# A state-space block on one core: two kinds of PSUM evacuation on ScalarE put later in a hand-written order

## The chip, the cores and the metric

One of the cores of a Trainium2 chip runs the whole program. The metric is the device time in microseconds (us) of one execution. The program's work is spread over TensorE (PE, its weight loads are PEld), VectorE (DVE), ScalarE (ACT), GpSimd (POOL) and the DMA queue of SyncE (SP).

## The reference, cut to what matters

For 16 batches of 512 tokens with 512 features, in float32:

```python
xn = layernorm(x)
x1, z = split(W_in @ xn)                    # 1024 channels each
u  = silu(conv4(x1) + conv_b)               # four taps along the tokens
dt_r, B, C = split(W_x @ u)                 # 32, 16, 16 rows
delta = softplus(W_dt @ dt_r + dt_bias)
for each of the 16 states n, along the tokens t:
    h[n,t] = h[n,t-1] * exp(delta*A[n]) + delta*u*B[n,t]
y   = sum_n h[n]*C[n] + D*u
s   = ((y * silu(z)) @ H) @ W_out.T
out = x + s * silu(xn @ sum_of_factors / sqrt(8) + bias)
```

(The kernel multiplies by silu(z) after H is folded into W_out; that is so before and after the change.)

## The kernel before, in words

The 1024 channels are eight tiles of 128 partitions with the 512 tokens along the free dimension. Two tiles make a pair, and the 16 states of a pair are 16 **steps**: four groups of 16 steps make a batch (64 steps), 16 batches make 1024 steps. One step k does, for both tiles of its pair: `decay` on ScalarE (L511, exp of delta times A into one of three PSUM banks `src`), `times_b` on GpSimd (L658, the driving term `dbu`, three buffers), the scan along the tokens on VectorE (L731), the product with C, and the sum over states on TensorE (L331, transposes that accumulate in the banks `yt`). Steps whose number in the group is 1, 4, 7, 10 or 13 are **pooled**: there GpSimd does the product with C (L670), in the others VectorE (L744).

Everything else of a batch (layernorm, projections, convolution, softplus, gate, output) is spread among the steps. The order of each engine's queue is written out by hand: every engine walks through the same list of times, 16 parts to a step (`slot`, L126), and issues what is due at a time. So a time such as 8.9 is a place in a queue and not a moment: engines meet only at semaphores, and one that waits holds up all behind it in its own queue. Within a step, `decay` for the next step stands at parts 2 and 10 of ScalarE's queue, the scans at parts 0 and 4 of VectorE's (0 and 6 in pooled steps), its products with C at 8 and 12. A decay waits until its `src` bank is free, three decays back (L515 to L521): for an ordinary step until its product with C is done, for a pooled step until its scan is.

The parts that the change touches:

- **The x half.** For each tile four matmuls (L375) fill the bank `pf`, at `x_at` (L58) and each 0.25 after it. ScalarE evacuates it with the last tap's weight and the bias (L570, at `x_at` + 1.3), VectorE adds the other three taps from the same bank (L782, at `taps_at`, L67). In the steady state a group holds two such tiles: at 0.65 and 8.9 in groups 0 and 1 of a batch, at 0.65 and 9.25 in group 2, at 4.7 and 8.9 in group 3. This holds for the tiles of batches 2 to 15, thus 14 times; the tiles of batches 0 and 1 have other times.
- **The same bank `pf`** also takes delta's matmuls (L400, at 7.7 and 8.4), which ScalarE evacuates twice (L585, L592). A matmul into `pf` waits for the taps of the last x tile and for the L592 of the last delta tile (L369 to L371, L396 to L399).
- **The transposed sums.** After a group's last step ScalarE copies `yt` to `yts` (L620, at 1.1 and 1.2 of the next group). TensorE then puts D times u into the freed bank (L413, at 1.6 and 1.65), and after that the sums of the new group accumulate. It transposes `yts` back into `px` (L451, at 2.2 and 3), and VectorE multiplies with the gate (L796, 1.15 later). The second transposition into `px` waits for the first product.
- **ScalarE's table windows.** Twice a group, at 5.25 and 14.25, ScalarE loads another table, does its silu work (L545, L552, L558) and loads the first table again (L648, L651).

Of the kernel before, what the change touches and what calls it, by code (L numbers as in the profile page):

```python
# [39 lines left out]
LN_SET, SILU_SET = "natural_log_exp_and_others", "silu_and_others"  # L40


WINDOWS = (5.25, 14.25)
FIRST_WINDOW = 2.25


def norm_at(b, j):

    return (-96 if b == 0 else -24 - PERIOD if b == 1 else 38.5 - 2 * PERIOD) + .5 * j

NORM_LOAD = (-8.5, -8.5, -5.6, -5.9)
NORM_STAT = (-5, -5.1, -3.9, -4)
NORM_APPLY = (-1.4, -1.3, .1, .3)


def x_at(b, i):  # L58

    if b == 0:  # L60
        return -88 + 8 * i
    if b == 1:
        return (.65, 8.9, 10.7, 16.65, 24.9, 26.7, 32.65, 40.47)[i] - PERIOD
    return (-6 + (i + 1) // 2) * NS + (4.7 if i == 1 else .65 if i % 2 else 9.25 if i == 0 else 8.9)


def taps_at(b, i):  # L67
    if b == 0:
        return x_at(b, i) + 2.5
    if b == 1 and i in (1, 4, 7):  # L70
        return x_at(b, i) + 1.5
    return (x_at(b, i) // NS) * NS + (5.6 if x_at(b, i) % NS < 4 else 6.4 if x_at(b, i) % NS < 6 else 14.6)


def x_silu_at(b, i):
# [41 lines left out]


def y_back_at(i):
    return (i // PAIR + 1) * NS + (2.2, 3)[i % PAIR]  # L120


BEGIN, END = -112, PERIOD + NS
# [43 lines left out]
def program(nc, x, w_in, w_x, w_dt, w_out, a_log, conv_w, chan, factors, bias, consts, bc_dram, out):  # L167
    ctx = ExitStack()
    with ctx:
# [160 lines left out]
        def _(e):  # L330
# [31 lines left out]
            def front(b, now):  # L362
                for i in range(DT):
                    for k in range(KT):
                        if now == slot(x_at(b, i) + .25 * k):
                            if k == 0:
                                if i == 0:
                                    e.wait_ge(n_xnt.sem, n_xnt.upto(b, TT))
                                if b > 0:  # L369
                                    e.wait_ge(n_tap.sem, (TAPS - 1) * begun["x"])  # L370
                                    e.wait_ge(n_abs.sem, begun["dt"])  # L371
                                elif i >= 3:
                                    e.wait_ge(n_tap.sem, n_tap.upto(b, (TAPS - 1) * (i - 2)))
                                e.wait_ge(n_wx[i % 2].sem, n_wx[i % 2].upto(b, i // 2 + 1))
                            mm = e.matmul(x_bank(b, i)[:, :], w_xt[i % 2][:, k, :], xnt[b % 2][:, k, :],  # L375
                                          start=k == 0, stop=k == KT - 1)
                            if k == KT - 1:
                                mm.then_inc(n_in.sem, 1)
                                begun["x"] += 1
                for i in range(DT):  # L380
                    if now == slot(XP + .4 * (i // 2)):
                        if i == 0:
                            e.wait_ge(n_sz.sem, begun["z"])
                            e.wait_ge(n_tap.sem, n_tap.upto(b, (TAPS - 1) * DT))
                            if b == 0:
                                e.wait_ge(n_xnt.sem, n_xnt.upto(1, TT))
                        e.wait_ge(n_u.sem, n_u.upto(b, i + 1))

                        h = i % 2 * NX
                        mm = e.matmul(pb[h:h + NX, :], wx_sb[:, i, :], ug[:, ring(b, i), :],  # L390
                                      start=i < 2, stop=i >= DT - 2)
                        if i == DT - 1:
                            mm.then_inc(n_xproj.sem, 1)
                for i in range(DT):
                    if now == slot(dt_at(i)):
                        e.wait_ge(n_tap.sem, (TAPS - 1) * begun["x"])  # L396
                        if i == 0:
                            e.wait_ge(n_xdbl.sem, n_xdbl.upto(b, 1))
                        e.wait_ge(n_abs.sem, begun["dt"])  # L399
                        e.matmul(pf[:, :], wdt_sb[0:RANK, i * P:(i + 1) * P], xdbl[0:RANK, :],  # L400
                                 start=True, stop=True).then_inc(n_dt.sem, 1)
                        begun["dt"] += 1

            def back(b, now):
                for i in range(DT):
                    t, p = i // PAIR, i % PAIR

                    if now == slot(t * NS + (1.6, 1.65)[p]):
                        e.wait_ge(n_du.sem, n_du.upto(b, i + 1))
                        if b > 0 or t > 0:  # L410
                            e.wait_ge(n_yts.sem, n_yts.upto(b, i - 1))
                        for j in range(TT):
                            mm = e.matmul(yt[p][:, j, :], du[:, p, j * P:(j + 1) * P], ident[:, :], is_transpose=True,  # L413
                                          start=j == 0, stop=False, skip_group_check=True)
                        mm.then_inc(n_dua.sem, 1)
                for i in range(DT):
                    for k in range(KT):
                        if now == slot(z_at(b, i) + .35 * k):
                            if k == 0:
                                if b == 0 and i == 0:  # L420
                                    e.wait_ge(n_xnt.sem, n_xnt.upto(1, TT))
                                elif b == 0 and i == 2:
                                    e.wait_ge(n_sz.sem, n_sz.upto(0, 1))
                                elif b == 0 and i == 3:
                                    e.wait_ge(n_sz.sem, n_sz.upto(0, 2))
                                elif i > 1 or b == 0 and i > 3:
                                    e.wait_ge(n_sz.sem, n_sz.upto(b, i))
                                elif i == 0:

                                    e.wait_ge(n_sz.sem, n_sz.upto(b, i))  # L430
                                    if b + 1 < BATCH:
                                        e.wait_ge(n_xnt.sem, n_xnt.upto(b + 1, TT))
                                elif b > 0:
                                    e.wait_ge(n_xdbl.sem, n_xdbl.upto(b, 1))
                                e.wait_ge(n_wz[i % 2].sem, n_wz[i % 2].upto(b, i // 2 + 1))
                            mm = e.matmul(z_bank(b, i)[:, :], w_zt[i % 2][:, k, :], xnt[b % 2][:, k, :],  # L436
                                          start=k == 0, stop=k == KT - 1)
                            if k == KT - 1:
                                mm.then_inc(n_z.sem, 1)
                                begun["z"] += 1  # L440
# [33 lines left out]
                                mm.then_inc(n_ffn.sem, 1)  # L474
                for j in range(TT):
                    for i in range(DT):
                        if now == slot(out_at(j) + .38 * i):
                            if i == 0:
                                if final(b):
                                    e.wait_ge(n_g.sem, n_g.upto(b, DT))  # L480
# [11 lines left out]
            e.wait_ge(p_ident, 16)  # L492
            for now in TIMES:
                step, part = divmod(now, PARTS)
                if part in (12, 14) and 0 <= step - 1 < STEPS and not pooled(step - 1):
                    accumulate(step - 1, part // 2 - 6)
                if part in (1, 3) and 0 <= step - 3 < STEPS and pooled(step - 3):
                    accumulate(step - 3, part // 2)
                if now == slot(x_at(0, 0) - 1.5):

                    e.wait_ge(p_wout, 2 * 16)
# [8 lines left out]
        def _(e):  # L510
# [48 lines left out]

            def front(b, now):  # L560
                for i in range(DT):
                    if now == slot(x_at(b, i) + 1.3):
                        e.wait_ge(n_in.sem, n_in.upto(b, i + 1))
                        if b == 1 and i == 0:
                            e.wait_ge(p_fadd, FACTORS - 1)
# [11 lines left out]
                    e.copy(sp[1][0:NX, :], pb[NX:2 * NX, :]).then_inc(n_half.sem, 1)  # L577
                for i in range(DT):
                    t = sp[i % 2]
                    if now == slot(dt_at(i) + .4):  # L580
                        e.wait_ge(n_dt.sem, n_dt.upto(b, i + 1))
                        if b * DT + i >= 4:
                            e.wait_ge(n_decay, (b * PERIOD + i // PAIR * NS - NS) * PAIR)
# [5 lines left out]
                        elif i >= 6 and b + 2 < BATCH:  # L589
# [1 line left out]
                            e.wait_ge(n_xturn.sem, n_xturn.upto(b + 2, 2))  # L591
                        e.activation(t[:, :], pf[:, :], ACT.Abs, bias=ch[:, 1, i:i + 1],  # L592
                                     scale=1.0).then_inc(n_abs.sem, 1)
                    if now == slot(dt_at(i) + .9):
                        e.wait_ge(n_abs.sem, n_abs.upto(b, i + 1))
                        e.activation(t[:, :], t[:, :], ACT.Exp, scale=-1.0).then_inc(n_exp.sem, 1)
                    if now == slot(dt_at(i) + 1.4):
# [3 lines left out]
            def back(b, now):  # L601
                for i in range(DT):
                    t, p = i // PAIR, i % PAIR
                    if now == slot(t * NS + (-5.6, -5.1)[p]):
# [5 lines left out]
                        elif t == 0 and b == 0:  # L610
                            e.wait_ge(n_xturn.sem, n_xturn.upto(1, TT))
                        e.activation(du[:, p, :], ug[:, ring(b, i), :], ACT.Identity, bias=0.0,
                                     scale=ch[:, 2, i:i + 1]).then_inc(n_du.sem, 1)
                    if now == slot((t + 1) * NS + (1.1, 1.2)[p]):
                        done = b * PERIOD + (t + 1) * NS
                        e.wait_ge(n_accd, dves(done))
                        e.wait_ge(n_accp, pools(done))
# [15 lines left out]
            for now in TIMES:  # L633
                step, part = divmod(now, PARTS)
                if now == slot(x_at(0, 0) - 1.25):
                    for i in range(DT):
                        e.wait_ge(p_h, i + 1)
                        e.copy(fold_b[i], src[i % 3][:, :]).then_inc(p_hcopy, 1)
                if part in (2, 10) and 0 <= step + 1 < STEPS:
                    decay(step + 1, part // 8)  # L640
                due(now, norm, front, back)
                if now < slot(XP):
                    silu(0, now, 0)
# [13 lines left out]
        def _(e):  # L657
# [61 lines left out]
            for now in TIMES:  # L719
                step, part = divmod(now, PARTS)  # L720
                if now == slot(x_at(0, 0) + 3):
                    fold()
                if part == 0 and 0 <= step + 2 < STEPS:
                    times_b(step + 2)
                if part == 8 and 0 <= step - 1 < STEPS and pooled(step - 1):
                    times_c(step - 1)
                due(now, norm, front, back)

        @block.vector
# [220 lines left out]
```

## Time and profile before

| | us |
|---|---|
| median of 3 runs (4114.7 to 4115.45) | 4114.87 |
| the profiled execution | 4114.08 |
| span of its trace | 4112.0 |
| busy: DVE | 3616.9 (88%) |
| busy: POOL | 3571.7 (87%) |
| busy: PE | 3331.8 (81%) |
| busy: ACT | 2459.4 (60%) |

The shares are of the span. The mean granted clock of TensorE was 0.864 of full speed. The views used below are the waits (who waited for whom), the groups of instructions by line, the timeline of one engine (start, length, engine, line, operation; in brackets the idle time before it and what ended it) and tables by stretch of time. Lengths in a timeline of merged instructions are from the first start to the last end.

### The profile page before, as it was taken

What the parts mean: (1) busy time and instruction counts of PE and PEld (TensorE: products, weight loads), DVE (VectorE), ACT (ScalarE), POOL (GpSimd) and SP (SyncE); (2) the same over time, 40 slices, a digit from 0 to 9 for tenths busy, and PEclk for the clock granted to TensorE, in tenths of its full rate; (3) what the DMA queues carried; (4) which work ended last, traced back from release to release, by engine and by line L of the source; (5) the groups of instructions that cost most, each with busy time, mean ns of one, the idle gap of its engine ahead of it and who ended that gap; (6) DMA issues with size and microseconds to landing.
All of it is one profiled execution on the core that took longest, in us unless ns stands there. A gap on an engine that the chain in (4) does not pass through costs nothing.

```text
span 4112.0 us, 45522 instructions
## 1 busy us (share of the span) xinstructions
PE 3331.8 (81%) x13840; PEld 1974.4 (48%) x13840; DVE 3616.9 (88%) x4264; ACT 2459.4 (60%) x3680; POOL 3571.7 (87%) x1708
## 2 busy tenths in 40 slices
PE   5777788788887888888887887888878888787877
PEld 2444445444454544545444454444545455454544
DVE  4879889889899998989899898898999889899996
ACT  3556666666666665656655666665666666666653
POOL 3878989889898988979889898888989889899996
PEclk8888888888888888888988888988888888888887
DMA  4444545555455554555555455554555545554553
GB/s 168 154 134 162 170 152 175 159 164 172 151 174 165 160 175 154 173 159 168 167 163 175 149 177 162 160 177 149 172 167 164 173 153 177 155 171 156 171 173 113
DMA packets 362932, 669.54 MB, mean 163 GB/s; under 512 B 40864, under 2 KB 41248, under 8 KB 361408
## 3 DMA queue, kind: packets, MB, share of 16 engines
q1 hardware_dynamic: 362688, 666.63, 51.0%
q8 instruction: 111, 1.82, 0.2%
q14 instruction: 133, 1.09, 0.1%
HBM read 648.64 MB, written 17.83 MB: 162 GB/s over the span
## 4 chain that ended last, share of the span: by engine, by line
PE 39%; DVE 29%; issue 23%; ACT 6%; POOL 2%; DMA 1%; SPq 0%; DVEq 0%; POOLq 0%; ACTq 0%
DVE src L742 13%; PE pf L375 10%; PE px L487 8%; DVE chd L751 7%; PE yt L340 7%; PE pb L436 5%; DVE hp L742 4%; PE pf L400 3%; DVE ug L782 3%; PE pb L390 2%; ACT src L523 1%; POOL dbu L667 1%; PE px L451 1%; ACT sp L592 1%; DVE ug L796 1%
## 5 line engine op out<-in xcount | busy, mean ns | idle before, releaser
L667 POOL TENSOR_TENSOR dbu<-ug,b_rep 128x1024 f32<-128x1024 f32 x1024 | 2406.0, 2358 | 371.3 <-DVE hp L742 236.0
L523 ACT ACTIVATE src<-delta,a_sb 128x512 f32<-128x512 f32 x2048 | 1377.6, 687 | 994.4 <-DVE chd L751 835.4
L742 DVE TENSOR_TENSOR_SCAN src<-src,dbu 128x512 f32<-128x512 f32 x1408 | 1660.9, 1212 | 264.4 <-ACT src L523 258.1
L340 PEld LDWEIGHTS yt<-ident,chd 128*128 128x128 f32 x5632 | 718.0, 153 | 550.4 <-issue 314.3
L340 PE MATMUL yt<-ident,chd 128*128 128x128 f32 x5632 | 844.0, 295 | 148.6 <-DVE chd L751 148.6
L751 DVE TENSOR_TENSOR chd<-src,c_rep 128x512 f32<-128x512 f32 x1408 | 903.2, 674 | 0.0
L742 DVE TENSOR_TENSOR_SCAN hp<-src,dbu 128x512 f32<-128x512 f32 x640 | 750.1, 1204 | 7.0 <-ACT src L523 6.9
L674 POOL TENSOR_TENSOR hp<-hp,c_rep 128x1024 f32<-128x1024 f32 x320 | 754.5, 2358 | 0.0
L375 PE MATMUL pf<-xnt,w_xt 128*128 128x512 f32 x984 | 631.8, 781 | 123.3 <-issue 89.9
L436 PE MATMUL pb<-xnt,w_zt 128*128 128x512 f32 x1008 | 553.4, 656 | 26.7 <-DVE xdbl L789 21.0
L487 PE MATMUL px<-wc_sb,ug 128*128 128x512 f32 x992 | 473.7, 597 | 0.8 <-DVE ug L796 0.8
L340 PE MATMUL yt<-ident,hp 128*128 128x128 f32 x2560 | 382.3, 299 | 111.4 <-POOL hp L674 111.3
L340 PEld LDWEIGHTS yt<-ident,hp 128*128 128x128 f32 x2560 | 329.6, 154 | 219.5 <-POOL hp L674 128.7
L375 PEld LDWEIGHTS pf<-xnt,w_xt 128*128 128x128 f32 x984 | 233.6, 255 | 400.3 <-issue 397.3
L782 DVE SCALAR_TENSOR_TENSOR ug<-pf,cw,ug 128x511 f32<-128x511 f32 x369 | 273.0, 740 | 94.2 <-ACT ug L570 80.5
L451 PE MATMUL px<-ident,yts 128*128 128x128 f32 x512 | 94.5, 316 | 219.7 <-DVE ug L796 219.0
L570 ACT ACTIVATE ug<-pf,ch,cw 128x512 f32<-128x512 f32 x123 | 95.8, 779 | 267.3 <-PE pf L375 267.3
L487 PEld LDWEIGHTS px<-wc_sb,ug 128*128 128x128 f32 x992 | 175.6, 192 | 153.1 <-issue 152.1
L436 PEld LDWEIGHTS pb<-xnt,w_zt 128*128 128x128 f32 x1008 | 181.0, 211 | 122.6 <-issue 82.4
L471 PE MATMUL px<-f_sb,xnt 128*128 128x512 f32 x512 | 231.3, 592 | 0.0
L690 POOL TENSOR_TENSOR delta<-delta,sp 128x512 f32<-128x512 f32 x128 | 165.9, 1297 | 58.8 <-ACT sp L599 58.8
L451 PEld LDWEIGHTS px<-ident,yts 128*128 128x128 f32 x512 | 67.3, 162 | 242.5 <-issue 241.6
(81 smaller groups left out, 2413.9 us busy)
## 6 DMA issues: line engine op xcount, KB each, us to landing
b_rep<-bc_dram SPq DMA_DIRECT2D x1024, 256.0 KB, 3.5
c_rep<-bc_dram SPq DMA_DIRECT2D x1024, 256.0 KB, 3.7
w_xt<-in_w_in SPq DMA_DIRECT2D x128, 256.0 KB, 4.0
w_zt<-in_w_in SPq DMA_DIRECT2D x128, 256.0 KB, 4.1
side<-in_x SPq DMA_DIRECT2D x64, 256.0 KB, 3.8
out<-side SPq DMA_DIRECT2D x64, 256.0 KB, 3.8
sp<-in_x SPq DMA_DIRECT2D x32, 256.0 KB, 4.2
du<-in_x SPq DMA_DIRECT2D x32, 256.0 KB, 3.3
```

The source lines that it names most:

```text
L340: mm = e.matmul(yt[i][:, j, :], data[:, m % 3, i, j * P:(j + 1) * P], ident[:, :], is_transpose=True, start=False, stop=k % NS == NS - 1 a ...
L375: mm = e.matmul(x_bank(b, i)[:, :], w_xt[i % 2][:, k, :], xnt[b % 2][:, k, :], start=k == 0, stop=k == KT - 1)
L436: mm = e.matmul(z_bank(b, i)[:, :], w_zt[i % 2][:, k, :], xnt[b % 2][:, k, :], start=k == 0, stop=k == KT - 1)
L451: mm = e.transpose(px[:, j * P:(j + 1) * P], yts[:, i % PAIR, j, :], ident[:, :])
L471: mm = e.matmul(px[:, :], xnt[b % 2][:, k, j * P:(j + 1) * P], f_sb[:, k, :], start=False, stop=k == KT - 1, skip_group_check=True)
L487: mm = e.matmul(out_bank(b, j)[:, :], ug[:, ring(b, i), j * P:(j + 1) * P], wc_sb[:, i, :], start=i == 0, stop=i == DT - 1)
L523: e.activation(src[q % 3][:, :], delta[:, tile % 4, :], ACT.Exp, bias=0.0, scale=a).then_inc(n_decay, 1)
L667: e.tensor_tensor(dbu[:, k % 3, :, :], ug[:, s:s + PAIR, :], b_rep[k % 3][:, None, :].broadcast_to([P, PAIR, TOK]), ALU.mult).then_inc(n_d ...
L674: e.tensor_tensor(hp[:, m % 3, :, :], hp[:, m % 3, :, :], c_rep[k % 4][:, None, :].broadcast_to([P, PAIR, TOK]), ALU.mult).then_inc(n_cp, 1)
L742: e.tensor_tensor_scan(to, src[q % 3][:, :], dbu[:, k % 3, i, :], 0.0, ALU.mult, ALU.add).then_inc(n_scan, 1)
L751: e.tensor_tensor(chd[:, m % 3, i, :], src[q % 3][:, :], c_rep[k % 4][:, :], ALU.mult).then_inc(n_cd, 1)
L782: e.scalar_tensor_tensor(out=ug[:, s, k:TOK], in0=x_bank(b, i)[:, 0:TOK - k], scalar=w, in1=ug[:, s, k:TOK], op0=ALU.mult, op1=ALU.add).th ...
```

## The change

The evacuation of the x half goes from 1.3 to 2.05 after `x_at`, the copies of the transposed sums from 1.1 and 1.2 to 2.1 and 2.17. The taps go from 5.6, 6.4 and 14.6 to 6.72, 7.15 and 14.72 (three taps, 0.15 apart), D times u from 1.6 and 1.65 to 1.91 and 1.98. The sums of ordinary steps in TensorE's queue go from parts 28 and 30 after their step's start to parts 33 and 35. The other rewritten conditions (decay, the products with B and C, the pooled sums) give the same parts as before, and numbers such as .5 written as 0.5 change nothing.

```diff
+ACC_DVE, ACC_POOL = 2.07, 3.07
+DECAY = 0.88
+TIMES_B, TIMES_C = 2.0, 1.5
...
 def taps_at(b, i):
...
-    return (x_at(b, i) // NS) * NS + (5.6 if x_at(b, i) % NS < 4 else 6.4 if x_at(b, i) % NS < 6 else 14.6)
+    return (x_at(b, i) // NS) * NS + (6.72 if x_at(b, i) % NS < 4 else 7.15 if x_at(b, i) % NS < 6 else 14.72)
...
-                    if now == slot(t * NS + (1.6, 1.65)[p]):
+                    if now == slot(t * NS + (1.91, 1.98)[p]):
                         e.wait_ge(n_du.sem, n_du.upto(b, i + 1))
...
-                if part in (12, 14) and 0 <= step - 1 < STEPS and not pooled(step - 1):
-                    accumulate(step - 1, part // 2 - 6)
-                if part in (1, 3) and 0 <= step - 3 < STEPS and pooled(step - 3):
-                    accumulate(step - 3, part // 2)
+                for i in range(PAIR):
+                    k, at = divmod(now - slot(ACC_DVE + .125 * i), PARTS)
+                    if at == 0 and 0 <= k < STEPS and not pooled(k):
+                        accumulate(k, i)
+                    k, at = divmod(now - slot(ACC_POOL + .125 * i), PARTS)
+                    if at == 0 and 0 <= k < STEPS and pooled(k):
+                        accumulate(k, i)
...
-                    if now == slot(x_at(b, i) + 1.3):
+                    if now == slot(x_at(b, i) + 2.05):
                         e.wait_ge(n_in.sem, n_in.upto(b, i + 1))
...
-                    if now == slot((t + 1) * NS + (1.1, 1.2)[p]):
+                    if now == slot((t + 1) * NS + (2.1, 2.17)[p]):
                         done = b * PERIOD + (t + 1) * NS
```

## Rows read from the trace of the kernel before

**Rows 1.** The waits, whole span: us in total, times, longest.

```profile
ACT ug L570 <- PE pf L375: 267.3, 104, 10.3
DVE src L742 <- ACT src L523: 258.1, 131, 7.3
```

**Rows 2.** One batch: length, busy of PE, PEld, DVE, ACT, POOL; clock, DMA.

```profile
2783.05:3032.22 249.17, 206.21 (x864) 122.13 (x865) 224.70 (x267) 152.78 (x230) 221.08 (x105) 0.87 0.53 165
```

**Rows 3.** Timeline of DVE: the five long stalls of this batch.

```profile
2792.91 1.23 DVE L742 TENSOR_TENSOR_SCAN src<-src,dbu 128x512 f32<-128x512 f32 x1 [5.49 <-ACT src L523]
...
2838.59 0.75 DVE L782 SCALAR_TENSOR_TENSOR ug<-pf,cw,ug 128x511 f32<-128x511 f32 x1 [3.24 <-ACT ug L570]
...
2857.55 1.23 DVE L742 TENSOR_TENSOR_SCAN src<-src,dbu 128x512 f32<-128x512 f32 x1 [2.46 <-ACT src L523]
...
2914.77 1.23 DVE L742 TENSOR_TENSOR_SCAN src<-src,dbu 128x512 f32<-128x512 f32 x1 [2.11 <-ACT src L523]
...
2976.10 1.23 DVE L742 TENSOR_TENSOR_SCAN src<-src,dbu 128x512 f32<-128x512 f32 x1 [4.22 <-ACT src L523]
```

**Rows 4.** Timeline of ACT: evacuations of the x tiles at 4.7 and 8.9.

```profile
2837.78 0.78 ACT L570 ACTIVATE ug<-pf,ch,cw 128x512 f32<-128x512 f32 x1 [3.69 <-PE pf L375]
...
2974.10 0.78 ACT L570 ACTIVATE ug<-pf,ch,cw 128x512 f32<-128x512 f32 x1 [3.49 <-PE pf L375]
```

**Rows 5.** Groups by line, whole span: busy us, mean ns of one, idle before.

```profile
L742 DVE TENSOR_TENSOR_SCAN src<-src,dbu 128x512 f32<-128x512 f32 x1408 | 1660.9, 1212 | 264.4 <-ACT src L523 258.1 <-POOL dbu L667 6.1
L751 DVE TENSOR_TENSOR chd<-src,c_rep 128x512 f32<-128x512 f32 x1408 | 903.2, 674 | 0.0
```

**Rows 6.** Timeline of PE: the x tile at 9.25.

```profile
2783.05 3.75 PE L375 MATMUL pf<-xnt,w_xt 128*128 128x512 f32 x4 [2.40 <-ACT sp L592]
2786.60 1.06 PE L340 MATMUL yt<-ident,chd 128*128 128x128 f32 x4
...
2789.16 0.60 PE L340 MATMUL yt<-ident,chd 128*128 128x128 f32 x4
...
2790.46 1.02 PE L375 MATMUL pf<-xnt,w_xt 128*128 128x512 f32 x2
```

**Rows 7.** Timelines, PE and DVE, group 3: last output matmuls, their product.

```profile
2842.76 1.02 PE L487 MATMUL px<-wc_sb,ug 128*128 128x512 f32 x2
...
2845.32 0.67 DVE L803 TENSOR_TENSOR gf<-px,gf 128x512 f32<-128x512 f32 x1
```

**Rows 8.** Timelines, ACT and DVE: decays behind a table window, groups 1, 2.

```profile
2954.46 1.30 ACT L523 ACTIVATE src<-delta,a_sb 128x512 f32<-128x512 f32 x2
...
3018.82 1.30 ACT L523 ACTIVATE src<-delta,a_sb 128x512 f32<-128x512 f32 x2
...
2955.19 1.23 DVE L742 TENSOR_TENSOR_SCAN src<-src,dbu 128x512 f32<-128x512 f32 x1 [0.66 <-ACT src L523]
```

**Rows 9.** Timelines of DVE and PE in group 0: last taps, first delta matmul.

```profile
2894.59 1.59 DVE L782 SCALAR_TENSOR_TENSOR ug<-pf,cw,ug 128x510 f32<-128x510 f32 x2
...
2901.94 1.12 PE L400 MATMUL pf<-xdbl,wdt_sb 32*128 32x512 f32 x2
```

**Rows 10.** Timelines, PE and DVE: D times u, projection, transposition back, gate.

```profile
2814.22 2.19 PE L413 MATMUL yt<-ident,du 128*128 128x128 f32 x8 [2.79 <-ACT yts L620]
...
2817.19 1.98 PE L390 MATMUL pb<-ug,wx_sb 128*64 128x512 f32 x4
...
2940.01 0.60 PE L451 MATMUL px<-ident,yts 128*128 128x128 f32 x4
...
2943.11 0.67 DVE L796 TENSOR_TENSOR ug<-px,sz 128x512 f32<-128x512 f32 x1
```

**Rows 11.** Timeline of PE: the sum that waits for GpSimd's last pooled product.

```profile
2872.69 1.97 PE L340 MATMUL yt<-ident,hp 128*128 128x128 f32 x8 [2.27 <-POOL hp L674]
```

**Rows 12.** PE, gate to delta, groups 0, 1: length, busy, clock, DMA.

```profile
2886.70:2901.94 15.24, 15.23 (x68) 1.00 0.59 195
2943.92:2961.94 18.02, 18.02 (x68) 0.84 0.62 197
```

More of the change, by code:

```diff
@@ L47, in norm_at @@
 def norm_at(b, j):
-    return (-96 if b == 0 else -24 - PERIOD if b == 1 else 38.5 - 2 * PERIOD) + .5 * j
+    return (-96 if b == 0 else -24 - PERIOD if b == 1 else 38.5 - 2 * PERIOD) + 0.5 * j
 NORM_LOAD = (-8.5, -8.5, -5.6, -5.9)
-NORM_STAT = (-5, -5.1, -3.9, -4)
-NORM_APPLY = (-1.4, -1.3, .1, .3)
+NORM_STAT = (-5.0, -5.1, -3.9, -4.0)
+NORM_APPLY = (-1.4, -1.3, 0.1, 0.3)
 def x_at(b, i):
@@ L63, in x_at @@
         return (.65, 8.9, 10.7, 16.65, 24.9, 26.7, 32.65, 40.47)[i] - PERIOD
-    return (-6 + (i + 1) // 2) * NS + (4.7 if i == 1 else .65 if i % 2 else 9.25 if i == 0 else 8.9)
+    return (-6 + (i + 1) // 2) * NS + (4.7 if i == 1 else 0.65 if i % 2 else 9.25 if i == 0 else 8.9)
 def taps_at(b, i):
@@ L119, in y_back_at @@
 def y_back_at(i):
-    return (i // PAIR + 1) * NS + (2.2, 3)[i % PAIR]
+    return (i // PAIR + 1) * NS + (2.2, 3.0)[i % PAIR]
 BEGIN, END = -112, PERIOD + NS
@@ L364, in front @@
                     for k in range(KT):
-                        if now == slot(x_at(b, i) + .25 * k):
+                        if now == slot(x_at(b, i) + 0.25 * k):
                             if k == 0:
@@ L380, in front @@
                 for i in range(DT):
-                    if now == slot(XP + .4 * (i // 2)):
+                    if now == slot(XP + 0.4 * (i // 2)):
                         if i == 0:
@@ L417, in back @@
                     for k in range(KT):
-                        if now == slot(z_at(b, i) + .35 * k):
+                        if now == slot(z_at(b, i) + 0.35 * k):
                             if k == 0:
@@ L476, in back @@
                     for i in range(DT):
-                        if now == slot(out_at(j) + .38 * i):
+                        if now == slot(out_at(j) + 0.38 * i):
                             if i == 0:
@@ L579, in front @@
                     t = sp[i % 2]
-                    if now == slot(dt_at(i) + .4):
+                    if now == slot(dt_at(i) + 0.4):
                         e.wait_ge(n_dt.sem, n_dt.upto(b, i + 1))
@@ L593, in front @@
                                      scale=1.0).then_inc(n_abs.sem, 1)
-                    if now == slot(dt_at(i) + .9):
+                    if now == slot(dt_at(i) + 0.9):
                         e.wait_ge(n_abs.sem, n_abs.upto(b, i + 1))
@@ L638, in _ @@
                         e.copy(fold_b[i], src[i % 3][:, :]).then_inc(p_hcopy, 1)
-                if part in (2, 10) and 0 <= step + 1 < STEPS:
-                    decay(step + 1, part // 8)
+                for i in range(PAIR):
+                    k, at = divmod(now + slot(DECAY) - 8 * i, PARTS)
+                    if at == 0 and 0 <= k < STEPS:
+                        decay(k, i)
                 due(now, norm, front, back)
@@ L722, in _ @@
                     fold()
[L723 to L726, printed above, removed]
+                k, at = divmod(now + slot(TIMES_B), PARTS)
+                if at == 0 and 0 <= k < STEPS:
+                    times_b(k)
+                k, at = divmod(now - slot(TIMES_C), PARTS)
+                if at == 0 and 0 <= k < STEPS and pooled(k):
+                    times_c(k)
                 due(now, norm, front, back)
```

## The prediction

> **What bounds the kernel now.** I read the waits first. Two totals nearly agree: ScalarE waits 267 us for the x matmuls ahead of their evacuation, and VectorE's scans wait 258 us for ScalarE's decays [rows 1]. The table by stretch comes next. One steady batch takes 249.17 us, VectorE is busy for 224.70 of it, GpSimd for 221.08 and TensorE for 206.21 [rows 2]. So no engine is full, two are near it, and what can be won is VectorE's 24 us of idle time in a batch. The timeline of VectorE says where these lie: 5.49, 3.24, 2.46, 2.11 and 4.22 us, 17.5 in all [rows 3], called S1 to S5 below. They stand in group 2 (tile at 9.25), group 3 (4.7, then 8.9), group 0 (8.9) and group 1 (8.9). The last engine named is ScalarE each time, but the timeline of ScalarE shows it sitting before an x evacuation that waits for TensorE [rows 4], with a decay queued behind it whose bank has long been free. The loop is: x matmuls late, evacuation waits, next decay waits behind it, scan waits.
>
> **The change: decays past the evacuation.** No instruction is added or removed. ScalarE's evacuation moves 0.75 step. Counted in slots, the decays at parts 2 and 10 go ahead of it as follows: tiles at 0.65, 4.7 and 9.25 get two more decays ahead, tiles at 8.9 one. With one more, VectorE can do a scan and two products before it needs the decay behind the evacuation: 1.21 + 2 x 0.67 = 2.56 us [rows 5], of which I take 2.4, since queued instructions overlap slightly at their ends. With two more, another scan fits: 3.6.
>
> - S1: 3.6 us of cover. Also, the sums of ordinary steps now stand 5 parts later in TensorE's queue, so those of step 8 (1.06 and 0.60 us) no longer lie between the first and last matmul of this tile, which ends 1.3 earlier than 2791.48 [rows 6]; the bounds are 0 and 1.66. I take 4.8 of 5.49.
> - S2: the taps, not a scan, wait here. They move behind both products of step 6 and the first scan of step 7, 2.4 us of work, and the evacuation, bound by TensorE, stays at 2837.78 [rows 4]. Won: 2.4 of 3.24.
> - That is partly given back at once. VectorE would reach the output product 2.4 earlier than 2845.32, at 2842.9, but the output matmuls end at 2843.8 [rows 7]. Lost: 0.9 (bounds 0 and 2.4).
> - S3: 2.4 of 2.46 covered.
> - S4: all 2.1.
> - S5: the earlier scan ended at 2976.10 - 4.22 = 2971.88. Cover lasts to 2974.3; the evacuation runs at 2974.10 for 0.78 [rows 4] and the decay behind it (0.7) ends at 2975.5. Before, that scan would have begun at 2976.10 + 2.4. Won: 2.9 of 4.22.
> - The tiles at 0.65 cause none of the five stalls; I count nothing.
>
> **The change: the taps.** They are three instructions of 0.75 us [rows 3], unchanged in number. At the tiles at 0.65 they filled time in which ScalarE was in its table window: in group 1 the decays come back at 2954.46 and the scan waited only 0.66 because the taps lay ahead of it [rows 8]. Now the taps come after, and this stall grows by up to their 2.2 us. Group 2 has the same shape (decays back at 3018.82 [rows 8]). What is late next is the matmul of delta, which TensorE reaches by its own path, and S5 and S1, which that path sets; so I put 0.3 for group 1, 0 for group 2, 0.6 for group 0, where the window is shorter (bounds 0 and 2.2 each).
>
> The taps also hold the bank `pf` longer. In group 0 the last one ended at 2894.59 + 1.59 = 2896.2 and delta's matmul began at 2901.94 [rows 9], 5.7 us of slack. The taps slip by three scans and two products, less what they overlap: 4.5 to 5.0. About 1 us of slack is left, so the cost is zero unless VectorE falls a further microsecond behind. The Trainium skill (PSUM — Partial Sum Buffer, section Summary: rules for kernel authors) says to evacuate promptly, which speaks against this change: by that rule delta's matmul would be late. The row's slack is why I do not follow it, and its case is the third rival.
>
> **The change: transposed sums and D times u.** The copies now follow decays that need step 17's scans, where they had followed ones that need step 16's products: the first copy is one product and one scan later (1.9 us), the second two scans (2.4). In group 3 TensorE already waited 2.79 for them, and now four matmuls of the x projection (1.98) go ahead of D times u [rows 10], so 0.4 is exposed at most; VectorE's other wait there (x projection) I leave as it is. In the other groups the transposition back ended at 2940.6 and the gate's product, its first reader, ran at 2943.11 [rows 10]: 2.5 us against a shift of 2.4. I take 0.5 per batch in all (bounds 0 and 1.5). Behind the waiting copy on ScalarE stand the decays of step 3, needed about 3.5 us later. The later sums in TensorE's queue free `chd` later, three ordinary steps ahead of need: nothing. The queues of GpSimd and SyncE are not moved, their DMAs neither.
>
> **Sum per batch.** 4.8 + 2.4 + 2.4 + 2.1 + 2.9 = 14.6 won; 0.9 + 0.3 + 0.6 + 0.5 = 2.3 given back; net 12.3. The pattern holds for the x tiles of batches 2 to 15, 14 times: 172 us. The tiles of batches 0 and 1 have other times, and some of their taps stand close behind the evacuation; I count nothing there. The profiled execution took 4114.1 (0.8 below the median of the runs): 4114.1 - 172 + 0.8 = 3943 us.
>
> **Rivals.**
> 1. *Half is handed back by GpSimd and TensorE.* GpSimd has only 28 us of idle time in a batch [rows 2] and gains less than VectorE where it was busy through a stall; TensorE waited 2.27 us for its last pooled product before it could finish a group's sums [rows 11]. If that product comes relatively later, copies, D times u and gate follow, and VectorE stalls at the gate instead. For: the 2.5 us of slack there is used up by the shift alone. Against: VectorE waited for GpSimd nowhere in the five stalls. At 1.7 us in three groups: 5.1 x 14 = 71 back, 4014 us.
> 2. *TensorE runs faster too.* The same 68 instructions from gate to delta took 15.24 us at a granted clock of 1.00 in group 0, but 18.02 at 0.84 in group 1 [rows 12], a mix of the levels 2.4 and 1.2 GHz, after an idle wait in both cases. If denser work keeps the clock up, that 2.8 and a like part of the x tile, together 4, go as well: 4 x 14 = 56, 3887 us. The Trainium skill (TensorE: Matmul & The Clock Gate, section HAM oscillation — how this bites in real kernels) says that waits make the clock fall again and again; by that rule fewer waits give this rival, though group 0 kept 1.00 after a wait.
> 3. *Slower: the bank `pf`.* VectorE falls over 1 us behind before the taps, delta's matmul waits for them, and with it delta's evacuations, the x tile at 8.9, its evacuation and the next scans. The place is the wait at L396. If all 4.5 us of the slip land in each of four groups, 18 a batch against 14.6 - 2.3 won: 5.7 x 14 = 80 slower, 4195 us. It decides when the average loss passes 3.1 a group. For: slack of only 1. Against: TensorE's way to delta starts at the gate, so it waits for VectorE there anyway.
> 4. *No effect.* The decays moved ahead find no free bank, and ScalarE waits there instead: 4115. Against: S4's and S5's decays ran right after the evacuation, their banks freed by scans that had ended.
>
> **How the numbers follow.** Forecast 0.55, rivals 0.20, 0.14, 0.07, 0.04 in order. The range must reach rivals 1 and 2 and their neighbours: 3875 to 4045. Faster by over 0.2% (8 us, about what a measurement of this kernel can tell from no change): 0.89; same 0.04; slower 0.07.
>
> **What would show it.** Right: ScalarE's wait ahead of L570 falls from 267 us to below 60; S1 to S5 shrink to 0.7, 0.8, 0, 0 and 1.3; a new stall of about 2 us stands behind the window at 5.25 in groups 1 and 2; a batch takes 237 us. Wrong: the gate's product (L796) waiting for L451 in every group (rival 1), L400 waiting for L782 (rival 3), the clock of group 1's stretch near 1.00 (rival 2), decays waiting where the evacuation waited (rival 4).

## The result and the profile after

The changed kernel took 3917.86 us (median of 4 runs, 3917.12 to 3921.15), the kernel before 4114.78 beside it. The ratio is 0.9523, 95% interval 0.9507 to 0.954. The forecast was 3943 in a range of 3875 to 4045; so 197 us went where 172 were expected.

In this kernel's numbering the scan is L756 (was L742), the decay L533 (L523), the x evacuation L580 (L570), the taps L796 (L782), delta's matmul L407 (L400) and its first evacuation L595, the copies L630 (L620), the sums L347 (L340), the transposition back L458 (L451), the gate L810 (L796) and the output product L817 (L803).

The page's busy line and, of the chain that ended last, the shares by engine:

```profile
PE 3212.8 (82%) x13840; PEld 1949.1 (50%) x13840; DVE 3611.9 (92%) x4264; ACT 2461.1 (63%) x3680; POOL 3565.6 (91%) x1708
...
POOL 29%; issue 22%; DVE 21%; PE 17%; ACT 7%; DMA 4%; SPq 0%; DVEq 0%; POOLq 0%; ACTq 0%
```

Busy times stayed as they were, except TensorE's: 3331.8 became 3212.8 with the same instructions, because it ran more of them at the higher clock (mean granted 0.896 in place of 0.864). VectorE and GpSimd are now busy for 92% and 91% of the span, and GpSimd leads the chain.

The waits over the whole span (us in total, times, longest), to be set beside [rows 1]:

```profile
PE yt L347 <- POOL hp L686: 251.4, 71, 5.8
POOL dbu L679 <- DVE hp L756: 170.8, 95, 6.8
...
DVE src L756 <- ACT src L533: 112.2, 120, 6.5
PE px L458 <- DVE ug L810: 104.1, 59, 3.4
...
ACT yts L630 <- PE yt L347: 89.8, 46, 4.3
...
ACT ug L580 <- PE pf L382: 75.8, 60, 5.2
```

ScalarE's wait ahead of the x evacuation fell from 267.3 to 75.8 and the scans' wait for decays from 258.1 to 112.2. In their place stands a chain that was smaller before: TensorE waits for GpSimd's pooled products (251 us in its matmul queue, 111 before), and the copies on ScalarE wait for the sums behind them (89.8, 16.5 before). In the timeline below VectorE waits for GpSimd itself for 0.19 us only.

The table by stretch for three batches in a row, for [rows 2] (each from a scan to the same scan of the next batch), and TensorE's way from gate to delta in groups 0 and 1 of the second of them, for [rows 12]:

```profile
2398.74:2632.46 233.72, 195.13 (x872) 118.55 (x871) 224.07 (x267) 152.86 (x230) 220.68 (x106) 0.93 0.56 176
2632.46:2867.41 234.95, 197.51 (x865) 120.67 (x864) 224.39 (x267) 152.74 (x230) 220.71 (x106) 0.91 0.55 175
2867.41:3105.30 237.89, 201.79 (x858) 121.88 (x857) 224.61 (x267) 152.85 (x230) 220.61 (x106) 0.89 0.57 173
```
```profile
2741.58:2756.81 15.23, 15.23 (x68) 1.00 0.58 188
2797.48:2812.72 15.24, 15.24 (x69) 1.00 0.58 179
```

Where the steady batches (2 to 13) took 249.2 us each before, three lengths now repeat. Their mean is 235.5 (the forecast was 237), and 13.7 x 14 = 191 us is nearly the whole gain; the rest lies in the first batches and the last. VectorE's idle time in the batch of 234.95 is 234.95 - 224.39 = 10.6 us, over all steady batches 11.2, where it was 24.5. Group 1's way from gate to delta lost the 2.8 us by which it had been longer than group 0's, in every steady batch; group 0's took 16.9 us, at a clock of 0.90, in one batch of three.

The timeline of VectorE with the stalls that answer to [rows 3] and those that are new:

```profile
2696.87 1.60 DVE L796 SCALAR_TENSOR_TENSOR ug<-pf,cw,ug 128x511 f32<-128x511 f32 x2 [0.94 <-ACT ug L580]
2702.10 0.69 DVE L817 TENSOR_TENSOR gf<-px,gf 128x512 f32<-128x512 f32 x1 [0.72 <-PE px L494]
...
2740.74 0.69 DVE L810 TENSOR_TENSOR ug<-px,sz 128x512 f32<-128x512 f32 x1 [0.26 <-PE px L458]
...
2750.66 1.23 DVE L756 TENSOR_TENSOR_SCAN src<-src,dbu 128x512 f32<-128x512 f32 x1 [0.64 <-ACT src L533]
...
2770.84 2.35 DVE L756 TENSOR_TENSOR_SCAN src<-src,dbu 128x512 f32<-128x512 f32 x2 [0.47 <-ACT src L533]
...
2806.56 1.23 DVE L756 TENSOR_TENSOR_SCAN src<-src,dbu 128x512 f32<-128x512 f32 x1 [0.64 <-ACT src L533]
...
2832.14 2.34 DVE L756 TENSOR_TENSOR_SCAN src<-src,dbu 128x512 f32<-128x512 f32 x2 [0.19 <-POOL dbu L679]
...
2867.41 1.23 DVE L756 TENSOR_TENSOR_SCAN src<-src,dbu 128x512 f32<-128x512 f32 x1 [2.06 <-ACT src L533]
...
2891.37 1.23 DVE L756 TENSOR_TENSOR_SCAN src<-src,dbu 128x512 f32<-128x512 f32 x1 [0.90 <-ACT src L533]
```

S1 is the row at 2891.37 (5.49 before), S2 at 2696.87 (3.24), S4 at 2770.84 (2.11), S5 the 0.19 at 2832.14 (4.22), now a wait for GpSimd. S3 (2.46) has no row here; in one batch of three it is 1.01. New are the output product in group 3 (0.72), the gate (0.26) and the stalls behind the table windows of group 2 (2.06) and group 0 (0.64, in one batch of three 1.73), which the taps used to fill. The 0.64 at 2806.56 is the window of group 1, where it was 0.66.

S1 too is not the same in every batch: the 0.90 stands in one of three, and the other two have none. TensorE's stretch with the x matmuls of that tile goes with it. The first line is the kernel before (two sums lie in it), then come a batch of the changed kernel without S1 and the one with S1 at 2891.37:

```profile
2783.05:2791.48 8.43, 8.43 (x20) 0.64 0.43 147
...
2647.35:2651.88 4.53, 4.53 (x12) 1.00 0.36 110
2882.58:2889.94 7.36, 7.36 (x12) 0.61 0.41 136
```

In all twelve steady batches S1 is 0.90 where this stretch runs at 0.61, and gone where it runs at 1.00.

ScalarE's timeline shows the copy's new wait, and those of TensorE and VectorE the slack of the bank `pf` in group 0, for [rows 9]:

```profile
2736.93 0.59 ACT L630 COPY yts<-yt 128x512 f32<-128x512 f32 x1 [2.83 <-PE yt L347]
```
```profile
2755.43 0.72 DVE L796 SCALAR_TENSOR_TENSOR ug<-pf,cw,ug 128x509 f32<-128x509 f32 x1
...
2756.81 1.12 PE L407 MATMUL pf<-xdbl,wdt_sb 32*128 32x512 f32 x2
```

The last tap ended at 2756.15 and delta's matmul began at 2756.81: of 5.7 us of slack 0.66 is left.

### The profile page after: what moved, and what is told of

It is laid out like the page before. It is cut to its first block, busy times and chain, and to the rows that moved or that the text cites. A ratio compares the mean times of both kernels' runs of the same rounds, so it can differ in the third digit from the quotient of the medians.

```text
span 3915.6 us, 45522 instructions
## 1 busy us (share of the span) xinstructions
PE 3212.8 (82%) x13840; PEld 1949.1 (50%) x13840; DVE 3611.9 (92%) x4264; ACT 2461.1 (63%) x3680; POOL 3565.6 (91%) x1708
## 3 DMA queue, kind: packets, MB, share of 16 engines
q8 instruction: 111, 1.82, 0.2%
q14 instruction: 133, 1.09, 0.1%
## 4 chain that ended last, share of the span: by engine, by line
POOL 29%; issue 22%; DVE 21%; PE 17%; ACT 7%; DMA 4%; SPq 0%; DVEq 0%; POOLq 0%; ACTq 0%
POOL dbu L679 18%; POOL hp L686 6%; DVE src L756 6%; DVE hp L756 5%; PE pf L382 4%; DVE chd L765 4%; PE yt L347 4%; DVE ug L796 4%; DMA c_rep<-bc_dram 4%; POOL delta L702 3%; PE pb L443 3%; PE px L494 2%; POOL ug L711 2%; ACT src L533 2%; ACT L663 1%
## 5 line engine op out<-in xcount | busy, mean ns | idle before, releaser
L533 ACT ACTIVATE src<-delta,a_sb 128x512 f32<-128x512 f32 x2048 | 1374.1, 687 | 890.1 <-DVE chd L765 683.3
L756 DVE TENSOR_TENSOR_SCAN src<-src,dbu 128x512 f32<-128x512 f32 x1408 | 1666.3, 1212 | 123.6 <-ACT src L533 112.2
L347 PEld LDWEIGHTS yt<-ident,chd 128*128 128x128 f32 x5632 | 714.3, 150 | 315.0 <-issue 264.2
L347 PE MATMUL yt<-ident,chd 128*128 128x128 f32 x5632 | 843.6, 287 | 23.9 <-DVE chd L765 23.9
L756 DVE TENSOR_TENSOR_SCAN hp<-src,dbu 128x512 f32<-128x512 f32 x640 | 755.5, 1205 | 5.7 <-ACT src L533 5.7
L347 PE MATMUL yt<-ident,hp 128*128 128x128 f32 x2560 | 441.3, 301 | 251.4 <-POOL hp L686 251.4
L443 PE MATMUL pb<-xnt,w_zt 128*128 128x512 f32 x1008 | 501.8, 622 | 26.0 <-DVE xdbl L803 21.0
L347 PEld LDWEIGHTS yt<-ident,hp 128*128 128x128 f32 x2560 | 335.9, 155 | 269.0 <-POOL hp L686 268.9
L494 PE MATMUL px<-wc_sb,ug 128*128 128x512 f32 x992 | 463.8, 594 | 0.8 <-DVE ug L810 0.8
L796 DVE SCALAR_TENSOR_TENSOR ug<-pf,cw,ug 128x511 f32<-128x511 f32 x369 | 270.2, 732 | 54.6 <-ACT ug L580 52.0
L595 ACT ACTIVATE delta<-pf,ch 128x512 f32<-128x512 f32 x128 | 87.4, 683 | 154.4 <-PE pf L407 154.4
L407 PE MATMUL pf<-xdbl,wdt_sb 32*128 32x512 f32 x256 | 147.8, 657 | 38.5 <-ACT sp L602 20.9
L458 PE MATMUL px<-ident,yts 128*128 128x128 f32 x512 | 85.9, 295 | 104.7 <-DVE ug L810 104.1
```

The lines of the kernel that those rows point to most:

```text
L347: mm = e.matmul(yt[i][:, j, :], data[:, m % 3, i, j * P:(j + 1) * P], ident[:, :], is_transpose=True, start=False, stop=k % NS == NS - 1 a ...
L494: mm = e.matmul(out_bank(b, j)[:, :], ug[:, ring(b, i), j * P:(j + 1) * P], wc_sb[:, i, :], start=i == 0, stop=i == DT - 1)
L533: e.activation(src[q % 3][:, :], delta[:, tile % 4, :], ACT.Exp, bias=0.0, scale=a).then_inc(n_decay, 1)
L756: e.tensor_tensor_scan(to, src[q % 3][:, :], dbu[:, k % 3, i, :], 0.0, ALU.mult, ALU.add).then_inc(n_scan, 1)
L796: e.scalar_tensor_tensor(out=ug[:, s, k:TOK], in0=x_bank(b, i)[:, 0:TOK - k], scalar=w, in1=ug[:, s, k:TOK], op0=ALU.mult, op1=ALU.add).th ...
```

## The experiments

Each edit is against the kernel before or the changed kernel, as said; times are medians beside runs of the kernel before on the same chip (4113.5 to 4114.4).

**The evacuation alone** (against the kernel before):

```diff
-                    if now == slot(x_at(b, i) + 1.3):
+                    if now == slot(x_at(b, i) + 2.05):
...
-    return (x_at(b, i) // NS) * NS + (5.6 if x_at(b, i) % NS < 4 else 6.4 if x_at(b, i) % NS < 6 else 14.6)
+    return (x_at(b, i) // NS) * NS + (5.6 if x_at(b, i) % NS < 4 else 7.15 if x_at(b, i) % NS < 6 else 14.6)
```

> The kernel before with the x evacuation alone at 2.05 (and the taps of the tile at 4.7 at 7.15, without which the two queues would wait for each other); other taps, copies, D times u and sums as before. Theory A (the gain is decays going ahead of the x evacuation): 3910 to 3950 us, since the stalls S2 to S5 shrink as in the changed kernel and the taps at 5.6 still fill the table window; only S1 keeps about 1.3 us a batch more. Rival B (the gain needs the copies and D times u out of the way too): above 4020 us.

Measured 3912.86 us, ratio 0.9513 (0.9497 to 0.9528). Theory A holds: this one move carries all of the gain, and the rest of the change adds nothing on top. The copies and D times u were not in its way.

Batches differ here too, and group 1 shows what TensorE's clock does to a stall. Its way from gate to delta ran at 0.85, 0.90 and 1.00 in three neighbouring batches (length, busy, clock, DMA), and behind the first two VectorE waits at the output product and again at S5's place:

```profile
2319.77:2337.55 17.78, 17.78 (x68) 0.85 0.63 200
2789.24:2806.11 16.87, 16.87 (x68) 0.90 0.60 192
2555.64:2570.88 15.24, 15.24 (x68) 1.00 0.58 192
```
```profile
2337.66 0.69 DVE L817 TENSOR_TENSOR gf<-px,gf 128x512 f32<-128x512 f32 x1 [1.09 <-PE px L494]
2350.99 2.35 DVE L756 TENSOR_TENSOR_SCAN src<-src,dbu 128x512 f32<-128x512 f32 x2 [1.09 <-ACT src L533]
...
2806.22 0.69 DVE L817 TENSOR_TENSOR gf<-px,gf 128x512 f32<-128x512 f32 x1 [0.72 <-PE px L494]
2819.08 1.23 DVE L756 TENSOR_TENSOR_SCAN src<-src,dbu 128x512 f32<-128x512 f32 x1 [0.63 <-ACT src L533]
```

At 1.00 both waits are gone. All twelve steady batches sort this way.

**The copies, D times u and the sums alone** (against the kernel before):

```diff
+ACC_DVE, ACC_POOL = 2.07, 3.07
...
-                    if now == slot(t * NS + (1.6, 1.65)[p]):
+                    if now == slot(t * NS + (1.91, 1.98)[p]):
...
-                    if now == slot((t + 1) * NS + (1.1, 1.2)[p]):
+                    if now == slot((t + 1) * NS + (2.1, 2.17)[p]):
```

> The kernel before with the copies of the transposed sums, D times u and the ordinary sums moved, x evacuation and taps as before. Theory A: 4085 to 4120 us, because none of the five stalls ends at a copy and only the x tile at 9.25 ends up to 1.3 us earlier, 14 times. Rival B: below 4060 us.

Measured 4060.04, ratio 0.9871 (0.9856 to 0.9886): 53 us won, more than theory A gave it and at the edge of rival B, though a quarter of the whole. Its VectorE timeline has S1 at 3.29 and S4 and S5 at 2.90 each:

```profile
2510.51 1.23 DVE L756 TENSOR_TENSOR_SCAN src<-src,dbu 128x512 f32<-128x512 f32 x1 [3.29 <-ACT src L533]
...
2633.59 1.23 DVE L756 TENSOR_TENSOR_SCAN src<-src,dbu 128x512 f32<-128x512 f32 x1 [2.90 <-ACT src L533]
...
2691.61 1.23 DVE L756 TENSOR_TENSOR_SCAN src<-src,dbu 128x512 f32<-128x512 f32 x1 [2.90 <-ACT src L533]
```

TensorE's stretch from gate to delta in groups 0 and 1 (length, busy, clock, DMA):

```profile
2604.74:2619.98 15.24, 15.24 (x69) 1.00 0.64 199
2662.76:2677.99 15.23, 15.23 (x68) 1.00 0.62 197
```

Group 1 runs at 1.00 here too, where the kernel before had 0.84. S5 fell by 1.3, to the size that S4 has behind the same stretch at the same clock, and S1 by 2.2, while S4 rose by 0.8. The gain comes from TensorE's path, which my sum for this part had left out.

**The sums without the copies** (against the kernel before: ACC_DVE of the last diff alone):

> The kernel before with the ordinary sums alone at parts 33 and 35, copies, D times u, x evacuation and taps as before. The run with the sums late, the evacuation late and the copies early took 130 us more than the changed kernel. Theory A (the copy waits for a sum that now stands beside it in TensorE's queue, and the decays behind the copy wait with it): slower than before, 4150 to 4250 us. Rival (that cost came from the evacuation and the copies together): 4070 to 4125.

Measured 4122.27, ratio 1.002 (1.0011 to 1.0029): slightly slower, far less than theory A said. ScalarE's wait at the copies did rise (16.5 to 50.2 us in total), and its wait ahead of the x evacuation fell (267 to 211). In VectorE's timeline S1 is down to 1.59, but S4 is up to 3.69, and new waits stand elsewhere; its idle time in a steady batch is 24.5 us as before.

**The copies put back in the changed kernel**:

```diff
-                    if now == slot(t * NS + (1.91, 1.98)[p]):
+                    if now == slot(t * NS + (1.6, 1.65)[p]):
...
-                    if now == slot((t + 1) * NS + (2.1, 2.17)[p]):
+                    if now == slot((t + 1) * NS + (1.1, 1.2)[p]):
```

> The changed kernel with the copies at 1.1 and 1.2 and D times u at 1.6 and 1.65 again, the ordinary sums left at parts 33 and 35. The sums of a group's last ordinary step now stand beside the copy that waits for them, so ScalarE waits for TensorE with decays of the next steps behind it. Theory A: the wait of 1.7 to 3.1 us that the changed kernel shows ahead of three copies a batch becomes longer and reaches VectorE: 3930 to 4000 us. Rival (the later place of the copies buys nothing): within 0.3% of 3918.

Measured 4048.83, ratio 0.9845 (0.983 to 0.9859): 131 us above the changed kernel, worse than expected. The waits of this kernel, a copy in its ScalarE timeline and the scan behind it in VectorE's:

```profile
ACT yts L630 <- PE yt L347: 188.2, 61, 4.9
```
```profile
2635.99 0.59 ACT L630 COPY yts<-yt 128x512 f32<-128x512 f32 x1 [4.90 <-PE yt L347]
```
```profile
2637.20 2.35 DVE L756 TENSOR_TENSOR_SCAN src<-src,dbu 128x512 f32<-128x512 f32 x2 [4.01 <-ACT src L533]
```

A copy that waits 4.90 us for sums holds the next decay, and the scan stalls 4.01. It is the x evacuation's mechanism again, with another evacuation in its place. In the changed kernel the late copies are what makes the late sums harmless; with neither of the two moved (and the early taps) the kernel is as fast (3912.86) as with both.

**The taps put back in the changed kernel** (those at 0.65, 8.9 and 9.25):

```diff
-    return (x_at(b, i) // NS) * NS + (6.72 if x_at(b, i) % NS < 4 else 7.15 if x_at(b, i) % NS < 6 else 14.72)
+    return (x_at(b, i) // NS) * NS + (5.6 if x_at(b, i) % NS < 4 else 7.15 if x_at(b, i) % NS < 6 else 14.6)
```

> The changed kernel with the taps of the tiles at 0.65, 8.9 and 9.25 put back to 5.6 and 14.6. Theory A with the path of TensorE as the bound of each group: the stalls behind the window (2.06, 0.64 and 0.64 us a batch) go, but idle time comes back ahead of the next evacuation, so 3905 to 3920 us, within 0.3% of the changed kernel. Rival C (the window stalls cost what they show): 14 x 3.3 = 47 us less, about 3870.

Measured 3910.44, ratio 0.9505 (0.9491 to 0.9519). Theory A holds: the stalls behind the window are gone from the timeline, and 1.39 us at an output product and 0.88 ahead of a scan have come instead.

```profile
2472.46 2.35 DVE L756 TENSOR_TENSOR_SCAN src<-src,dbu 128x512 f32<-128x512 f32 x2 [0.88 <-ACT src L533]
...
2632.09 0.69 DVE L817 TENSOR_TENSOR gf<-px,gf 128x512 f32<-128x512 f32 x1 [1.39 <-PE px L494]
```

**Some tiles only** (against the kernel before, taps as before). First the late tiles, then the one at 9.25, then the three at 8.9:

```diff
-                    if now == slot(x_at(b, i) + 1.3):
+                    if now == slot(x_at(b, i) + (2.05 if x_at(b, i) % NS > 8 else 1.3)):
...
+                    if now == slot(x_at(b, i) + (2.05 if b > 1 and i == 0 else 1.3)):
...
+                    if now == slot(x_at(b, i) + (2.05 if b > 1 and i > 0 and x_at(b, i) % NS > 8 else 1.3)):
```

> The kernel before with the x evacuation at 2.05 only for the tiles in the second half of a group (8.9 and 9.25, and 10.7 of batch 1); the tiles at 0.65 and 4.7, all taps, copies and sums as before. Theory A: S1, S3, S4 and S5 shrink as in the run that moves the evacuation alone, S2 stays at 3.24, of which that run won 2.3 and lost 0.7 again at the output product: 1.6 to 2.4 us a batch more, so 3935 to 3950 us. Rival (the tile at 0.65 matters too): above 3960.

Measured 3917.22, ratio 0.9526 (0.9512 to 0.954): a miss, only 4 us above the run with all tiles. The stall S2 stands in full, yet no wait at the output product follows it in group 3, and S3 is down to 0.45:

```profile
2458.75 0.75 DVE L796 SCALAR_TENSOR_TENSOR ug<-pf,cw,ug 128x511 f32<-128x511 f32 x1 [3.24 <-ACT ug L580]
...
2478.00 2.35 DVE L756 TENSOR_TENSOR_SCAN src<-src,dbu 128x512 f32<-128x512 f32 x2 [0.45 <-ACT src L533]
```

So the stall is there and costs little. Against the run with all tiles, group 3 takes 1.4 us longer from its first scan to the next group's (62.3 against 60.9, means over the steady batches), but group 0 behind it 1.2 less (55.9 against 57.1): there the output product waits 0.2 us in place of 0.85 and a scan 0.1 in place of 0.7. A wait of VectorE early on took the place of later waits.

> The kernel before with the x evacuation at 2.05 for the tile at 9.25 alone (one of eight, batches 2 to 15). Theory A, terms that add up: cover of 3.6 us on S1's 5.49, 14 times, 50 us less: 4055 to 4075. Rival (time handed over to the next group's TensorE path and lost there): above 4085.

Measured 4066.14, ratio 0.9884 (0.9869 to 0.9899): 47.5 us, as theory A had it; S1 fell from 5.49 to 1.82:

```profile
2511.10 1.23 DVE L756 TENSOR_TENSOR_SCAN src<-src,dbu 128x512 f32<-128x512 f32 x1 [1.82 <-ACT src L533]
```

> The kernel before with the x evacuation at 2.05 for the tiles at 8.9 alone (three of eight, batches 2 to 15). Theory A, terms that add up: S3 2.0, S4 1.7 and S5 2.9 us as in the run that moved all late tiles, 6.6 x 14 = 92 us less: 4010 to 4035. If the clock of TensorE in group 1 and at the tile at 9.25 depends on all of them together, the two runs of single tiles win less than the 197 us of both at once: their sum below 170.

Measured 3979.03, ratio 0.9667 (0.9651 to 0.9683): 135 us, beyond the 92 of theory A. With the 47.5 that makes 182 of the 197 that both together win, so the sum is above the bound of 170 that I had set for a dependence on all tiles together. Whether the other 15 are a gain from the combination is not shown, since the run of all late tiles also moves tiles of batch 1, which these two leave alone. Part of what theory A leaves out is TensorE's clock: S1, whose tile this run doesn't move, is 4.2 us where the tile's stretch ran at 0.76 and 5.3 where it ran at 0.66. The four executions of this one program order themselves by its mean: 0.892 gave 3972.3, 0.889 gave 3975.9, 0.885 gave 3982.2 and 0.881 gave 3990.6.

**Further the same way** (in the changed kernel, `+ 2.05` becomes `+ (2.8 if b > 1 else 2.05)`):

> The changed kernel with the x evacuation a further 0.75 step later (2.8) for batches 2 to 15: one more decay or two go ahead of it. Theory A (the cover is complete, each group now runs at the pace of TensorE's path and of GpSimd): within 0.4% of the changed kernel, 3900 to 3930 us. Rival (waits for the evacuation still cost): 3880 or less.

Measured 3914.3, ratio 0.9513 (0.9499 to 0.9528). ScalarE's wait ahead of the evacuation falls further, from 75.8 to 25.4, and the time stays: the cover was complete.

**The bank held longer** (in the changed kernel, the taps' `6.72` becomes `7.9`):

> The changed kernel with the taps of the tiles at 0.65 at 7.9 in place of 6.72, so the bank of the x tile is held for about two scans (2.3 us) more and delta's matmul, due at 7.7, has to wait for the last tap. Theory A with the third rival's mechanism (about 0.6 us of slack in the changed kernel's trace, then every further microsecond goes into TensorE's path): 1.2 to 2.2 us in three groups of a batch, 3960 to 4015 us. Rival (the bank is free early enough, nothing waits): below 3930.

Measured 3971.98, ratio 0.9659 (0.9643 to 0.9675): 54 us, in the range of theory A. A steady batch takes 238.9 us, 3.4 more; groups 0 and 1 are 1.8 and 1.9 longer, groups 2 and 3 are not, so it was not three groups. In TensorE's timeline delta's matmul waits for the last tap, 2.15 us in groups 0 and 1 and 1.0 in group 2:

```profile
2561.08 1.12 PE L407 MATMUL pf<-xdbl,wdt_sb 32*128 32x512 f32 x2 [2.15 <-DVE ug L796]
```

**The output product later** (`out_at(j) + 3.6` becomes `+ 4.2`, first in the run with the evacuation alone, then in the one with the taps put back):

> The run that moved the evacuation alone (3912.9), with VectorE's output product 0.6 step later (4.2 after out_at in place of 3.6), behind the second scan and the products of its step. That product waited 0.7 to 0.8 us for TensorE in three groups of a batch, 2.3 in all. Theory A (TensorE's path bounds only group 3, so two of the three waits turn into time): 3885 to 3905 us. Rival (idle time moves to the next meeting point): within 0.2% of 3913.

Measured 3914.45, ratio 0.9513 (0.9499 to 0.9527).

> The changed kernel with the taps of the tiles at 0.65, 8.9 and 9.25 put back (3910.4 by itself) and the output product 0.6 step later. Theory A: 3885 to 3903 us. Rival: within 0.2% of 3910.

Measured 3909.71, ratio 0.9504 (0.949 to 0.9518). The rival holds in both. The wait of 0.7 to 0.8 us left the product and stands ahead of the next scan, as the first kernel's VectorE timeline shows:

```profile
2464.39 2.36 DVE L756 TENSOR_TENSOR_SCAN src<-src,dbu 128x512 f32<-128x512 f32 x2 [0.77 <-ACT src L533]
...
2520.43 2.36 DVE L756 TENSOR_TENSOR_SCAN src<-src,dbu 128x512 f32<-128x512 f32 x2 [0.82 <-ACT src L533]
```

The decay it waits for stands behind delta's evacuation on ScalarE, which waits for the same stretch of TensorE. The two runs with the taps put back lie lowest, 0.2% under the changed kernel, but the intervals overlap with its own; no version is shown to be better.

## Why the prediction was right, point by point

**The loop.** It was right that the x evacuation in ScalarE's order held decays whose banks were free: moved by itself, it gives the whole gain.

**S1 to S4.** Forecast to remain: 0.7, 0.8, 0 and 0; measured, as means over the steady batches, 0.3, 0.94, 0.3 and 0.2. The covers counted from two or three instruction lengths held: for S1 the run of its tile alone won 3.7 where 3.6 were counted. The loss of 0.9 at the output product came as 0.72.

**S5 was mis-sized.** I left 1.3 of it and had the evacuation stay at TensorE's old place. Measured 0.16 (mean), and a wait of 1.08 us at the output product of that group went too:

```profile
2962.05 0.69 DVE L803 TENSOR_TENSOR gf<-px,gf 128x512 f32<-128x512 f32 x1 [1.08 <-PE px L487]
```

This is the mechanism of rival 2, which I had priced at 4 us a batch with a chance of 0.14, and both of its parts came: 2.8 us in group 1's stretch in every steady batch, and 2.8 (7.36 to 4.53) at the tile at 9.25 in two of three. Where the clock stays low, as in the batches at 0.85 of the run with the evacuation alone, 1.09 us of S5 and the wait at the product are still there, so the forecast of S5 fits TensorE at its old pace. In VectorE's stalls it shows as 1.1 us each at S5 and at the product, and 0.9 at S1. Whether it made the 25 us beyond the forecast is not shown: the run with the evacuation alone, with a lower clock in group 1's stretch in seven of twelve steady batches, is as fast. The Trainium skill's rule that waits bring the clock down (TensorE: Matmul & The Clock Gate, section HAM oscillation — how this bites in real kernels) agrees in direction with group 1 (1.31 us of wait and 1.00 in the batch shown, 3.31 and 0.84 before). It does not with group 0, which ran at 1.00 after 3.89 us of wait before and in one batch of three at 0.90 after 2.82 now:

```profile
2505.81:2522.74 16.93, 16.93 (x69) 0.90 0.63 189
```

So the length of the wait by itself does not tell the clock, and the cause of its rise is not shown.

**The taps.** The stall behind the window came in group 2 (2.06, where I had put 0) and in group 0 (1.0 in the mean, where I had put 0.6), and did not grow in group 1 (0.64 after 0.66; 0.3 forecast); why not is not shown. I had put only 0.9 for all three because TensorE's path sets the end. As idle time of VectorE that was too little, 3.1; as time of the kernel it holds, since putting the taps back took these stalls away and changed 0.2%. The taps' own move thus buys nothing.

**Copies and D times u.** I had them as a cost of 0.5 us hidden by slack. The gate waits 0.26 us in one group of this batch. What I did not see is that together with the late sums they win 53 us (the late sums alone lose 8), and that this gain is not additional to the evacuation's. No run moves the copies without the sums.

**A sum of terms.** It came out within 25 us partly by luck, because errors cancelled. In idle time of VectorE a batch, the five stalls gave 15.6 us for 14.6, mostly by S5, and the product of group 1 gave 1.1 that was not in the sum; the window stalls took 3.1 for 0.9. S2's 2.4 less 0.9 was counted as 1.5 a batch, 21 us; the run without it lost 4. The tiles at 8.9 were worth 135 and not the 91 of their terms (6.5 x 14).

**The rivals.** Rival 1's chain is there (TensorE waits 251 us for pooled products, the copies 90) without its price. Rival 2's sign came, the clock of 1.00 in group 1; the time lies not quite half-way from the forecast to its 3887. Rival 3 was near: 0.66 us of slack remain, and holding the bank about two scans longer costs 54 us. So the Trainium skill's rule to evacuate promptly (PSUM — Partial Sum Buffer, section Summary: rules for kernel authors) holds here only from the point at which the next user of the bank arrives; before that the later evacuation was the faster one. Rival 4 fell. Two of the marks were off: ScalarE's wait was to fall below 60 and stands at 75.8, and the new stall behind the window came in group 2 and not in group 1.

**What stays open.** Why seven differently ordered kernels all lie between 3910 and 3918 was not settled. Their steady batches last 235.3 to 235.9 us in the mean, though single batches range from 233 to 238.5 and the mean of a single group differs by up to 2.7 us from run to run. So they share a pace, and it follows neither the waits that were moved nor TensorE's mean clock (0.887 to 0.9). GpSimd leads the chain at 29%, but it too is idle for 14 us of a batch (234.95 - 220.71); no run took work from it.

## What to carry to other kernels

When an engine that feeds the bound one waits in an in-order queue, look at what stands behind the waiting instruction: if it could run, put the waiting one behind as many of them as the wait is long. Count the slack of what the moved instruction holds (here the bank, 5.7 us before and 0.66 after), for it is the next thing to wait. And price each stall by an experiment of its own before adding them up; two waits on the path of one engine are one wait.

## What was not expected of the hardware

The same program can take times 18 us apart, in the order of TensorE's granted clock: 3972.3 at 0.892 to 3990.6 at 0.881 in the run with the tiles at 8.9. Within one execution of the run with the evacuation alone, two neighbouring batches took 238.46 and 233.41 us:

```profile
2163.32:2401.78 238.46, 197.11 (x865) 117.35 (x864) 225.37 (x266) 152.27 (x230) 220.94 (x106) 0.91 0.54 173
2401.78:2635.19 233.41, 195.64 (x865) 118.58 (x864) 224.82 (x266) 152.35 (x230) 221.26 (x106) 0.91 0.55 177
```

Their mean clocks are equal, but the clock falls at other places. In the first, a stretch from gate to delta came at 0.85 (a mix of 2.4 and 1.2 GHz) after TensorE had waited 4.81 us; in the second, one came at 1.00 after 3.38 us:

```profile
2261.63:2279.47 17.84, 17.84 (x69) 0.85 0.64 196
2555.64:2570.88 15.24, 15.24 (x68) 1.00 0.58 192
```

So a mean clock does not tell which stalls a batch has; the clock of the stretch before the stall does, as the runs above show for S1 and S5. That the place of the low clock makes the two lengths is argued, not shown: with the next batch (234.67) the three take 706.54 us, and three of the changed kernel, with the clock low at other places, 706.56.
